# First expert layer: norm, router and choice of tokens put per batch between the steps of the next batch's softmax attention

## The chip, the cores and the metric

The kernel runs on one core of one Trainium2 chip. The metric is the device time of one execution in microseconds (us). Engines: PE (TensorE), DVE (VectorE), ACT (ScalarE), POOL (GpSimd) and SP, which here only issues DMAs.

## What is computed

Four batches of 1024 tokens with 128 channels go through softmax attention, an expert layer, a linear attention and the same expert layer again, each with a norm ahead of it and added to its input:

```python
x = x + attn_a(layernorm(x))          # 16 heads of 64, causal softmax
x = x + ffn(layernorm(x))             # 64 experts, 6 per token
x = x + attn_b(layernorm(x))
x = x + ffn(layernorm(x))

def ffn(x):
    scores = sigmoid(x @ router_weight.T)
    _, top_idx = top_k(scores + expert_bias, 6)
    probs = top_scores / sum(top_scores)
    # the first CAP = 48 tokens of each expert, in order of the token's number
    xs = zeros((E * CAP + 1, h)).at[slot].set(x[token_of])
    y = gelu(xs @ w1) @ w2            # per expert
    out = zeros((t, h)).at[token_of].add(y[slot] * pair_w)
    return out + gelu(x @ sw1.T) @ sw2.T        # the shared expert
```

A token's row and its weights go to a table in HBM, from which the rows of the chosen tokens are gathered. Which 48 tokens an expert takes is known only when all four batches have been through the router.

## The kernel before

`attention_a` works through 32 pairs of heads, 8 per batch, one after the other (pair 0 to 7 of batch 0, then of batch 1, and so on). A pair has 8 steps, one for each block of 128 queries; step i handles (i+1) x 128 keys, so steps grow. In a step, for each of the two heads h, PE makes the scores in the PSUM bank `S[h]` (L422, high and low part of K, and the causal mask L425), DVE takes their maximum (L666), ACT the exponentials with the row sum (L579). One step later PE turns the probabilities (L442), DVE copies head 0's from PSUM and ACT head 1's (L643, L555), and another step later PE multiplies them with V (L455). Each step also makes one eighth of the next pair's projections in bank `G` (L387, L390, L394), which ACT or DVE empties. Roundings of Q and K for the next pair are done by ACT in steps 2, 4 and 6 (L538) and by DVE in steps 3, 4 and 5 (L303 for Q, L304 for K); POOL makes the low parts from them (L711, L718) and has to be done before the next pair begins. In step 2 PE turns the inverted row sums of the pair before into `S[h]`'s second half (L465), DVE scales that pair's output with them (L651), and in steps 4 and 5 the output projection is added to `YT` (L611). Every engine works through a list in fixed order, written out by these loops, and waits on semaphores; scores of step i+1 wait for the exponentials of step i of the same head.

After the last pair the projected output is turned back and added to X (L512, L701). Then the first expert layer runs alone: `layernorm` for all four batches (L140 to L151), `router`, in which each batch of 8 tiles is normalised (L977, POOL), turned (L865), multiplied with the router's weights (L874), scored (L944), ranked (L1014 to L1028), and turned into a row of keys per expert (L1045). Tokens are then chosen for all batches at once: six rounds of an 8-fold maximum and a replacement over 128 x 2048 keys (L1057, L1058), six more over 64 x 96 (L1063, L1064), a table of slots (L923, L1067 to L1070). PE and ACT run the shared expert meanwhile (L896, L913, L951, L962), POOL adds it to X (L997), SP loads the expert weights (L845 to L849). `routed` begins with the gathers (L1153).

Of the kernel before, what the change touches and what calls it, by code (L numbers as in the profile page):

```python
# [11 lines left out]
ds = bass.ds  # L12
# [62 lines left out]

def build(nc, x, ident_in, causal_in, wqk_in, wv_in, wu_in, bu_in,
# [3 lines left out]
    with ctx:  # L80
# [13 lines left out]
        attention_a(nc, x, X, XT, mean_var, rstd, shift, ident, ident_in, causal_in, wqk_in, wv_in, wu_in, bu_in)  # L94
        if stop == "a":
            return store(nc, X, out, sem)
        w1 = sb("w1", [P, HE, P])
        w2 = sb("w2", [P, HE, P])
        keylow = sb("keylow", [P, T // 2])
        experts(nc, X, XT, mean_var, rstd, shift, ident, rw_in, eb_in, w1_in, w2_in, w1, w2, keylow, sw1_in, sw2_in,  # L100
                keyrow_in, table, 0, out)
        if stop == "f":
            return store(nc, X, out, sem)
        attention_b(nc, X, mean_var, rstd, shift, ident, wqB_in, wkvB_in, wpB_in, bpB_in, headmask_in)
        if stop == "b":
            return store(nc, X, out, sem)
        experts(nc, X, XT, mean_var, rstd, shift, ident, rw_in, eb_in, w1_in, w2_in, w1, w2, keylow, sw1_in, sw2_in,
                keyrow_in, table, 1, out)
# [51 lines left out]
def transpose_x(nc, X, XT, xb, rstd, shift, ident, ident_loaded, banks):  # L160
# [3 lines left out]
    with ctx:  # L164
# [5 lines left out]
        doubled = ctx.enter_context(nc.semaphore("doubled_a"))  # L170
# [24 lines left out]
        def _(act):  # L195
            for g in range(NG):
                act.wait_ge(turned, g + 1)
                nc.scalar.activation(XT[:, g * GC:(g + 1) * GC], banks[g % R][:, :], ACT.Copy).then_inc(copied, 1)
                if g < N // GC:
                    act.wait_ge(copied, g + 1)  # L200
                    nc.scalar.activation(xb[:, 0, g * GC:(g + 1) * GC], XT[:, g * GC:(g + 1) * GC], ACT.Copy)\
                        .then_inc(doubled, 1)

        @block.gpsimd
        def _(pool):
            pool.wait_ge(copied, N // GC)
            pool.nop(nofuse=True)
            nc.gpsimd.tensor_copy(xb[:, 1, :], XT[:, 0:N])


def attention_a(nc, x, X, XT, mean_var, rstd, shift, ident, ident_in, causal_in, wqk_in, wv_in, wu_in, bu_in):
    ctx = ExitStack()
    with ctx:
# [19 lines left out]
        xb = sb("xb", [P, 2, N])  # L233


        QT = sb("QT", [P, N])
        KT = sb("KT", [P, N])
        Q2 = sb("Q2", [P, 2, 2, N], F32R)
        KH = sb("KH", [P, 2, 2, N], F32R)
        KL = sb("KL", [P, 2, 2, N], F32R)  # L240
# [4 lines left out]
        YT = sb("YT", [P, T])  # L245
# [16 lines left out]
        bias_set = sem("bias_set")  # L262
# [23 lines left out]
        y_added = sem("y_added")  # L286
# [9 lines left out]

        HI, LO = slice(0, HD), slice(HD, P)
# [1346 lines left out]
```

## Time and profile before

| | us |
|---|---|
| three runs, median (lowest to highest) | 1790.71 (1786.07 to 1792.32) |
| the profiled execution | 1790.81 |
| its span, first to last instruction | 1789.0 |
| busy: PE, DVE, ACT, POOL | 1626.2, 1180.3, 894.0, 653.7 |

Durations are taken from the profiled execution; 1.8 us of its time lie around the span. In the profile a line such as L666 is the source line of the kernel before; `<-` separates what an instruction writes from what it reads, numbers of buffers are left out. Matmuls are pipelined and their ends modelled, so neighbours overlap and a busy PE is not PE at its peak. A table in the trace's timeline gives start, duration, engine and line, and in brackets the idle time of that engine just before and what ended it.

### The profile page before, as it was taken

Reading aid. Unit: us, or ns where it says so; the run is one execution under the profiler, and the core shown is the slowest. Engines: PE = TensorE matmul, PEld = TensorE weight load, DVE = VectorE, ACT = ScalarE, POOL = GpSimd, SP = SyncE. Lnnn points to the kernel's source line nnn. Section 1 sums busy time; section 2 is a strip of 40 time slices with the busy share of each in tenths; the row PEclk is TensorE's granted clock in tenths of the full one; section 3 lists DMA queues with packets and bytes.
Section 4 is the critical chain, followed back from the end, with each engine's and each line's share of the span. In section 5 each row is a group of like instructions: output and inputs, shape, how many; then the busy total and the mean of one; then the engine's idle time right before and its main releaser. Section 6 shows DMA issues by size and latency. Waiting matters only on the chain. (4 is left out here: it accounts for less than half of the span.)

```text
span 1789.0 us, 34049 instructions
## 1 busy us (share of the span) xinstructions
PE 1626.2 (91%) x12578; PEld 1261.9 (71%) x12578; DVE 1180.3 (66%) x2306; ACT 894.0 (50%) x1939; POOL 653.7 (37%) x389
## 2 busy tenths in 40 slices
PE   4799999999999999999999999998577996658799
PEld 2577777777777777777777777776455784546577
DVE  5466676667766676667666676666684695568567
ACT  2466666666666666666666666664131102223110
POOL 1543445334443345334443345333427001042700
PEclk8899999999999999999999999999587998958899
DMA  3010000000010000100000000100352000030201
GB/s 82 4 34 17 18 18 18 33 17 18 18 34 18 17 18 17 34 17 18 18 28 23 17 17 18 34 18 1 78 141 51 3 1 9 1 93 9 54 1 47
DMA packets 54429, 49.79 MB, mean 28 GB/s; under 512 B 12160, under 2 KB 49024, under 8 KB 53888
## 3 DMA queue, kind: packets, MB, share of 16 engines
q1 hardware_dynamic: 51968, 42.94, 8.2%
q0 software_dynamic: 2304, 4.72, 1.1%
q8 instruction: 103, 1.69, 0.4%
q14 instruction: 54, 0.44, 0.1%
HBM read 22.48 MB, written 8.39 MB: 17 GB/s over the span
## 5 line engine op out<-in xcount | busy, mean ns | idle before, releaser
L666 DVE TENSOR_REDUCE negmax<-S 128x1 f32<-128x640 f32 (+7 forms) x512 | 386.3, 754 | 273.3 <-PE S L425 254.1
L579 ACT ACTIVATE probs<-S,negmax 128x640 f32<-128x640 f32 (+7 forms) x512 | 379.4, 741 | 346.3 <-DVE negmax L666 339.7
L442 PEld LDWEIGHTS TP<-ident,probs 128*128 128x128 f32 x2320 | 257.3, 141 | 149.2 <-issue 93.9
L718 POOL TENSOR_TENSOR KL<-KT,KH 64x1024 fp32r<-64x1024 f32 x132 | 321.5, 2436 | 107.7 <-ACT KH L538 91.9
L442 PE MATMUL TP<-ident,probs 128*128 128x128 f32 x2320 | 355.8, 281 | 4.9 <-ACT PT L555 1.1
L455 PE MATMUL O<-PT,V 128*64 128x128 f32 x4668 | 313.1, 279 | 0.0
L422 PE MATMUL S<-KH,Q 128*128 128x512 f32 (+3 forms) x768 | 302.0, 393 | 11.1 <-POOL KL L718 11.1
L643 DVE COPY PT<-TP 128x512 f32<-128x512 f32 (+3 forms) x386 | 203.2, 554 | 132.4 <-PE TP L442 128.8
L711 POOL TENSOR_TENSOR Q<-QT,Q 64x1024 fp32r<-64x1024 f32 x66 | 156.5, 2371 | 360.6 <-ACT Q L538 338.1
L455 PEld LDWEIGHTS O<-PT,V 128*64 128x64 f32 x4668 | 250.9, 137 | 20.5 <-issue 5.6
L422 PE MATMUL S<-KL,Q 128*128 128x512 f32 (+3 forms) x768 | 256.2, 346 | 0.0
L555 ACT ACTIVATE PT<-TP 128x512 f32<-128x512 f32 (+3 forms) x386 | 173.4, 485 | 71.9 <-PE TP L442 71.9
L422 PEld LDWEIGHTS S<-KH,Q 128*128 128x128 f32 x768 | 147.4, 192 | 27.7 <-issue 12.7
L422 PEld LDWEIGHTS S<-KL,Q 128*128 128x128 f32 x768 | 146.6, 191 | 11.1
L387 PE MATMUL G<-xb,wqk 128*128 128x512 f32 x264 | 145.9, 635 | 3.7 <-PEq L164 1.5
L725 POOL COPY rinv_wide<-rinv 128x1024 f32<-128x1024 f32 x33 | 34.4, 1042 | 237.3 <-DVE rinv L655 237.3
L425 PE MATMUL S<-causal,ident_bf 128*128 128x128 bf16 x512 | 117.9, 230 | 0.0
L579 ACT ACTIVATION_READ_ACCUMULATOR probs<-S,negmax 128x1 f32 x512 | 99.4, 194 | 0.0
L425 PEld LDWEIGHTS S<-causal,ident_bf 128*128 128x128 bf16 x512 | 49.2, 96 | 61.4 <-issue 55.8
L1296 DVE TENSOR_SCALAR hot_f<-keylow,slot_key_f 128x512 fp32r<-128x512 f32 x192 | 80.4, 482 | 1.9 <-PE acc_f L1200 1.4
L394 PE MATMUL G<-wv,xb 128*128 128x128 f32 x528 | 75.2, 286 | 1.4 <-ACT KT L519 0.7
L1230 PE MATMUL late_f<-hot_f,yh_f 128*128 128x512 f32 x192 | 76.1, 396 | 0.0
(174 smaller groups left out, 2112.7 us busy)
## 6 DMA issues: line engine op xcount, KB each, us to landing
xb<-XT SPq DMA_DIRECT2D x32, 512.0 KB, 3.4
wqk<-wqk_in SPq DMA_DIRECT2D x32, 128.0 KB, 2.1
table<-xn_f SPq DMA_DIRECT2D x8, 512.0 KB, 4.0
w<-w_in SPq DMA_DIRECT2D x8, 512.0 KB, 8.1
wu<-wu_in SPq DMA_DIRECT2D x33, 64.0 KB, 2.9
X<-x_in SPq DMA_DIRECT2D x4, 512.0 KB, 6.0
keyrow_f<-keyrow_in SPq DMA_DIRECT2D x4, 512.0 KB, 6.0
table<-weights_f SPq DMA_DIRECT2D x8, 256.0 KB, 2.6
```

Source lines behind the costliest of these rows:

```text
L387: last = nc.tensor.matmul(G[:, :], wqk[:, par, "qk".index(kind), :], xb[:, par, cols], start=True, stop=True)
L422: nc.tensor.matmul(S[h][:, a * P:b * P], Q2[:, u, h, i * P:(i + 1) * P], part[:, u, h, a * P:b * P], start=part is KH, stop=part is KL and ...
L425: nc.tensor.matmul(S[h][:, i * P:(i + 1) * P], ident_bf[:, :], causal[:, :], start=False, stop=True).then_inc(scores_ready, 1)
L442: last = nc.tensor.transpose(TP[n % 2][:, (k - a) * P:(k - a + 1) * P], probs[:, h, pi % 2, k * P:(k + 1) * P], ident[:, :])
L455: last = nc.tensor.matmul(O[OWN[h], (pi % GT) * P:(pi % GT + 1) * P], V[:, pu, k, h * HD:(h + 1) * HD], PT[:, h, pi % 2, k * P:(k + 1) * P ...
L555: nc.scalar.activation(PT[:, 1, pi % 2, a * P:b * P], TP[(m + r) % 2][:, 0:(b - a) * P], ACT.Copy).then_inc(pt_act, 1)
L579: nc.scalar.activation(probs[:, h, i % 2, 0:w], S[h][:, 0:w], ACT.Exp, bias=negmax[:, i % 2, h:h + 1], accum_out=rowsum[:, u, i, h:h + 1]) ...
L643: nc.vector.tensor_copy(PT[:, 0, pi % 2, a * P:b * P], TP[r % 2][:, 0:(b - a) * P])\
L666: nc.vector.tensor_reduce(out=negmax[:, i % 2, h:h + 1], in_=S[h][:, 0:(i + 1) * P], op=ALU.max, axis=AX.X, negate=True).then_inc(max_read ...
L711: nc.gpsimd.tensor_tensor(Q2[OTHER[h], par, h, :], QT[OWN[h], :], Q2[OWN[h], par, h, :].bitcast(F32), ALU.subtract).then_inc(q_split, 1)
L718: nc.gpsimd.tensor_tensor(KL[rows, par, h, :], KT[OWN[h], :], KH[OWN[h], par, h, :].bitcast(F32), ALU.subtract).then_inc(k_split, 1)
L1296: nc.vector.tensor_scalar(hot2(i), keylow[:, b * GC:(b + 1) * GC], slot_key[:, 1, n:n + 1], None, ALU.is_equal).then_inc(hot2_ready, 1)
```

## The change

The first expert layer loses its own `layernorm` and `router`; a class `Route` does their steps for one batch at a time, inside `attention_a`. For batches 0, 1 and 2 the steps are placed between those of the next batch's 8 pairs: in the code `r` is the number of the pair within its batch and `i` the step, and each call stands behind what the engine does in that step anyway. Batch 3 is handled behind the last pair, with the shared expert for all batches. The choice of tokens is made per batch over 128 x 512 keys and merged with the list kept so far (64 x 144). `YT` holds two batches in place of four, the copies of the input for the projections and their 32 DMAs go (PE reads `XT`), and the expert weights lie where the high and low parts of Q and K were, so that they are loaded after the last scores. The second expert layer keeps `layernorm` and `router` as they were.

```diff
-    tag = f"f{layer}"
-    layernorm(nc, X, mean_var, rstd, shift, tag)
...
+    def dve_stats(self, dve, b):
+        if b:
+            dve.wait_ge(self.stat_step, 2 * BT * b)
+        for k in range(BT):
+            self.nc.vector.bn_stats(self.stats[:, k, :], self.X[:, b * BT + k, :]).then_inc(self.stat_step, 1)
...
+    def act_std(self, act, b):
+        act.wait_ge(self.var_ready, b + 1)
+        r = self.rstd[:, self.tiles(b)]
+        self.nc.scalar.activation(r, r, ACT.Sqrt).then_inc(self.std_ready, 1)
...
+    def pool_normalise(self, pool, b):
+        pool.wait_ge(self.shift_ready, b + 1)
...
+            t = b * BT + k
+            self.nc.gpsimd.tensor_scalar(self.xn[:, k, :], self.X[:, t, :], self.rstd[:, t:t + 1], self.shift[:, t:t + 1],
+                                         ALU.mult, ALU.add).then_inc(self.normed, 1)
...
+    def pe_turn_x(self, pe, b, banks):
+        for h in range(2):
+            pe.wait_ge(self.normed, BT * b + GT * (h + 1))
+            for k in range(GT):
+                last = self.nc.tensor.transpose(banks[h][:, k * P:(k + 1) * P], self.xn[:, h * GT + k, :], self.ident[:, :])
+            last.then_inc(self.turned, 1)
...
+    def act_copy_x(self, act, b, banks):
+        for h in range(2):
+            act.wait_ge(self.turned, 2 * b + h + 1)
+            at = b * N + h * GC
+            self.nc.scalar.activation(self.XT[:, at:at + GC], banks[h], ACT.Copy).then_inc(self.xt_copied, 1)
...
+    def pe_logits(self, pe, b, bank):
+        pe.wait_ge(self.xt_copied, 2 * (b + 1))
+        for k in range(BT):
+            at = b * N + k * P
+            last = self.nc.tensor.matmul(bank[:, k * E:(k + 1) * E], self.XT[:, at:at + P], self.rw[:, :],
+                                         start=True, stop=True)
+        last.then_inc(self.logits_ready, 1)
...
+    def dve_pick(self, dve, r):
+        found = self.first[:, r * 8:(r + 1) * 8]
+        self.link(dve, self.nc.vector.max(found, self.keys[:, :]))
+        self.link(dve, self.nc.vector.match_replace(self.keys[:, :], found, self.keys[:, :], -1.0))
...
+            for h in range(2):
+                sp.dma_start(keylow[h * E:(h + 1) * E, :], keyrow_in[:, 0:T // 2]).then_inc(w_loaded, 16)
+            for c in range(B):
+                m = slice(c * HE // B, (c + 1) * HE // B)
+                sp.dma_start(w1[:, m, :], w1_in.rearrange("m p f -> p m f")[:, m, :]).then_inc(w_loaded, 16)
+                sp.dma_start(w2[:, m, :], w2_in.rearrange("m p c -> p m c")[:, m, :]).then_inc(w_loaded, 16)
+            route.sp_store_x(sp, B - 1)
+            route.sp_store_w(sp, B - 1)
...
+            def route_products(pe, pair):
+                b, r = pair // PAIRS - 1, pair % PAIRS
+                if b >= 0 and r == 1:
+                    turn_y(b, FREE)
+                elif b >= 0 and r == 3:
+                    route.pe_turn_x(pe, b, FREE)
+                elif b >= 0 and r == 4:
+                    route.pe_logits(pe, b, FREE[0])
+                elif b >= 0 and r == 5:
+                    route.pe_turn_mask(pe, b, FREE[0])
...
+            def route_banks_read(pe, pair):
+                b, r = pair // PAIRS - 1, pair % PAIRS
+                if b >= 0 and r == 1:
+                    pe.wait_ge(x_added, 2 * b + 2)
+                elif b >= 0 and r == 3:
+                    pe.wait_ge(route.xt_copied, 2 * b + 2)
+                elif b >= 0 and r == 4:
+                    pe.wait_ge(route.scored, b + 1)
+                elif b >= 0 and r == 5:
+                    pe.wait_ge(route.keys_ready, b + 1)
...
+            turn_y(B - 1, LAST)
+            pe.wait_ge(x_added, 2 * B)
+            route.pe_turn_x(pe, B - 1, LAST)
+            route.pe_logits(pe, B - 1, LAST[0])
+            pe.wait_ge(exp_ready, EXP0 + 2 * BT * NP)
+            pe.wait_ge(ot_scaled, 2 * NP + 2)
+            pe.wait_ge(pt_dve, ONE + NP * EV_PAIR + ev_count(-1))
+            pe.wait_ge(pt_act, ONE + NP * EV_PAIR + ev_count(-1))
+            shared_first(0)
+            shared_first(1)
+            shared_second(0)
+            shared_first(2)
+            shared_second(1)
+            route.pe_turn_mask(pe, B - 1, LAST[1])
+            for q in range(2, NG):
+                if q + 1 < NG:
+                    shared_first(q + 1)
+                shared_second(q)
+            pe.wait_ge(route.scored, B)
+            route.pe_slots(pe, LAST[0])
...
+            def route_act(pair, i):
+                b, r = pair // PAIRS - 1, pair % PAIRS
+                if b >= 0 and r == 1 and i == 7:
+                    route.act_std(act, b)
+                elif b >= 0 and r == 3 and i == 1:
+                    route.act_copy_x(act, b, FREE)
+                elif b >= 0 and r == 4 and i == 1:
+                    route.act_score(act, b, FREE[0])
...
+            def route_dve(pair, i):
+                b, r = pair // PAIRS - 1, pair % PAIRS
+                if b < 0:
+                    return
+                if r == 1 and i == 1:
+                    join(b, FREE)
+                elif r == 1 and i == 2:
+                    route.dve_stats(dve, b)
+                elif r == 1 and i == 3:
+                    route.dve_aggr(dve, b)
+                elif r == 1 and i == 4:
+                    route.dve_var(dve, b)
+                elif r == 2 and i == 1:
+                    route.dve_shift(dve, b)
+                elif r == 4 and i == 2:
+                    route.dve_bias(dve, b)
+                elif r == 4 and i in (3, 4):
+                    route.dve_top(dve, b, i - 3)
+                elif r == 4 and i in (5, 6):
+                    route.dve_drop(dve, b, i - 5)
+                elif r == 4 and i == 7:
+                    route.dve_mask(dve, b)
+                elif r == 5 and i == 1:
+                    route.dve_keys(dve, b, FREE[0])
+                elif r == 5 and i >= 2:
+                    route.dve_pick(dve, i - 2)
+                elif r == 6 and i == 1:
+                    route.dve_total(dve, b)
+                elif r == 6 and i == 2:
+                    route.dve_lists(dve)
+                elif r == 6 and i >= 3:
+                    route.dve_merge(dve, i - 3)
+                elif r == 7 and i == 1:
+                    route.dve_merge(dve, 5)
+                elif r == 7 and i == 2:
+                    route.dve_keep(dve)
...
+            def route_pool(pair):
+                b, r = pair // PAIRS - 1, pair % PAIRS
+                if b >= 0 and r == 2:
+                    route.pool_normalise(pool, b)
+                elif b >= 0 and r == 5:
+                    route.pool_chosen(pool, b)
+                elif b >= 0 and r == 6:
+                    route.pool_weights(pool, b)
```

What moves, on ACT, in steps 1 and 2 of pair 4 of batch 1 (`scores_f` is the router's, `OT` the attention's output, `wide` the rounded Q and K); before:

```order
L579 ACTIVATE probs,rowsum<-S,negmax 128x256
L555 ACTIVATE PT<-TP 128x128
L564 ACTIVATE OT<-O 128x512
L579 ACTIVATE probs,rowsum<-S,negmax 128x384 x2
L555 ACTIVATE PT<-TP 128x256
L538 ACTIVATE Q<-QT 64x1024
```

and in the changed kernel:

```order
L936 ACTIVATE probs,rowsum<-S,negmax 128x256
L903 ACTIVATE PT<-TP 128x128
L204 ACT_TABLE_LOAD
L204 ACTIVATE scores_f<-S 128x512
L921 ACTIVATE OT<-O 128x512
L936 ACT_TABLE_LOAD
L936 ACTIVATE probs,rowsum<-S,negmax 128x384 x2
L903 ACTIVATE PT<-TP 128x256
L886 ACTIVATE wide<-QT 64x1024
```

A sigmoid has come in, with a load of its table ahead of it and one of the exponential's table behind it. The same stands at the end of pair 1 with a root (L153).

On DVE, steps 2 and 3 of pair 5 of batch 1, where two rounds of the choice come in; before:

```order
L651 TENSOR_TENSOR OT<-S,OT 128x512 x2
L666 TENSOR_REDUCE negmax<-S 128x1
L643 COPY PT<-TP 128x384
L666 TENSOR_REDUCE negmax<-S 128x1
L303 CAST Q<-QT 64x1024
L666 TENSOR_REDUCE negmax<-S 128x1
```

and in the changed kernel:

```order
L1044 TENSOR_TENSOR OT<-S,OT 128x512 x2
L287 MAX first_f<-keys_f 128x8
L288 MATCH_REPLACE keys_f<-first_f,keys_f 128x512
L1105 TENSOR_REDUCE negmax<-S 128x1
L1036 COPY PT<-TP 128x384
L1105 TENSOR_REDUCE negmax<-S 128x1
L287 MAX first_f<-keys_f 128x8
L288 MATCH_REPLACE keys_f<-first_f,keys_f 128x512
L561 CAST wide<-QT 64x1024
L1105 TENSOR_REDUCE negmax<-S 128x1
```

A round stands ahead of the maximum of the next step, and one ahead of the rounding of Q, on which POOL waits.

On PE behind the last pair, where before came the turn of all four batches and then the router:

```order
L674 MATMUL G<-OT,wu 128x512 x2
L749 MATMUL G<-ident,YT 128x128 x4
L749 MATMUL O<-ident,YT 128x128 x4
L182 MATMUL G<-ident,xn_f 128x128 x4
L182 MATMUL O<-ident,xn_f 128x128 x4
L195 MATMUL G<-rw,XT 128x64 x8
L778 MATMUL S<-XT,sw 128x512 x4
L788 MATMUL TP<-sw,probs 128x128 x8
L778 MATMUL S<-XT,sw 128x512 x2
L788 MATMUL TP<-sw,probs 128x128 x8
L275 MATMUL O<-ident,mask_f 128x128 x4
```

One batch is turned, normalised and scored there; the turn of its mask (L275) stands behind the first two of the shared expert's eight parts (L778, L788), and the table of slots (L310) behind the last.

## Rows read from the trace of the kernel before

**Rows 1.** Windows: busy time per engine, then granted clock (1.00 is 2.4 GHz)

```profile
200.00:600.00 400.00, 398.87 (x3439) 307.31 (x3438) 267.27 (x404) 261.79 (x589) 167.30 (x76) 1.00 0.06 21
1276.00:1306.00 30.00, 18.60 (x96) 16.83 (x96) 25.45 (x122) 6.00 (x8) 9.12 (x14) 0.50 0.28 79
1309.00:1338.00 29.00, 28.62 (x162) 20.54 (x160) 28.42 (x25) 13.73 (x17) 8.90 (x7) 1.00 0.79 191
```

**Rows 2.** Timeline from the last attention output to the first gather: start, duration

```profile
1246.06 0.69 DVE L696 TENSOR_TENSOR YT<-G,YT 128x512 f32<-128x512 f32 x1 [1.28 <-PE G L390]
...
1263.52 6.95 POOL L977 TENSOR_SCALAR xn_f<-X,rstd,shift 128x128 f32<-128x128 f32 x16
...
1270.24 3.67 PE L874 MATMUL lg_f<-rw_f,XT 128*128 128x64 f32 x16 [1.11 <-ACT XT L935]
...
1306.23 5.08 PE L896 MATMUL tp_f<-XT,sw_f 128*128 128x512 f32 x8
...
1337.65 0.60 ACT L962 ACTIVATE shared_out_f<-so_f 128x512 f32<-128x512 f32 x1 [0.76 <-PE so_f L913]
...
1340.92 4.44 PE L923 MATMUL st_f<-ident,placed_f 64*128 64x8 f32 x20 [3.30 <-DVEq L1065]
...
1347.50 1.88 POOL L1153 DMA_INDIRECT rows_f<-table,gather_idx_f  x1 [7.79 <-SPq L1075]
```

**Rows 3.** Timeline of the same stretch, DVE's steps

```profile
1252.49 1.65 DVE L140 BATCH_NORM_STATS2 stats_f<-X 128x6 f32<-128x128 f32 x8 [0.96 <-PEq L736]
...
1275.58 1.11 DVE L1018 MAX8 top_f<-biased_f 128x8 f32<-128x64 f32 x8
...
1278.55 0.69 DVE L1028 TENSOR_TENSOR mask_f<-marked_f,biased_f 128x512 bf16<-128x512 f32 x1
...
1308.30 2.29 DVE L1057 MAX8 first_f<-keys_f 128x8 f32<-128x2048 f32 x1
...
1313.02 2.30 DVE L1057 MAX8 first_f<-keys_f 128x8 f32<-128x2048 f32 x1
...
1337.04 0.25 DVE L1063 MAX8 placed_f<-both_f 64x8 f32<-64x96 f32 x1
...
1337.68 0.25 DVE L1063 MAX8 placed_f<-both_f 64x8 f32<-64x96 f32 x1
```

**Rows 4.** Groups by line and shape, DVE, 200 to 600 us; behind the bar busy, then idle before

```profile
L666 DVE TENSOR_REDUCE negmax<-S 128x1 f32<-128x1024 f32 x22 | 26.9, 1224 | 23.5 <-PE S L425 23.5
...
L666 DVE TENSOR_REDUCE negmax<-S 128x1 f32<-128x640 f32 x22 | 18.0, 819 | 0.3
...
L666 DVE TENSOR_REDUCE negmax<-S 128x1 f32<-128x512 f32 x22 | 15.1, 685 | 0.0
...
L666 DVE TENSOR_REDUCE negmax<-S 128x1 f32<-128x384 f32 x22 | 12.1, 552 | 23.7 <-PE S L425 23.7
```

**Rows 5.** Timeline of one pair (it begins near 793.4), DVE

```profile
809.01 1.80 DVE L303 CAST Q<-QT 64x1024 fp32r<-64x1024 f32 x1
...
815.93 0.89 DVE L643 COPY PT<-TP 128x512 f32<-128x512 f32 x2 [0.51 <-PE TP L442]
...
818.44 0.69 DVE L304 CAST KH<-KT 64x1024 fp32r<-64x1024 f32 x1
```

**Rows 6.** Timeline of the same pair, POOL

```profile
807.89 2.37 POOL L711 TENSOR_TENSOR Q<-QT,Q 64x1024 fp32r<-64x1024 f32 x1 [9.78 <-ACT Q L538]
...
818.99 2.38 POOL L718 TENSOR_TENSOR KL<-KT,KH 64x1024 fp32r<-64x1024 f32 x1 [0.43 <-POOL KL L718]
```

**Rows 7.** Timeline of the same pair, ACT and PE at step 2's begin

```profile
802.37 0.28 ACT L555 ACTIVATE PT<-TP 128x128 f32<-128x128 f32 x1 [1.14 <-PE TP L442]
...
803.50 0.60 PE L465 MATMUL S<-ident,rinv_wide 128*128 128x128 f32 x4
```

**Rows 8.** Timeline ahead of the first pair, ACT

```profile
45.42 1.28 ACT L544 ACT_TABLE_LOAD   x1
46.72 0.20 ACT L544 ACTIVATE exp_warm<-ident 128x1 f32<-128x1 f32 x1
```

## What the change is predicted to do

> **What bounds the kernel now.** I read the windows first, to see which engine each stretch leans on, then the timeline of the stretch that the change dissolves, then the groups by shape inside the attention, where its work goes. The stretch runs from the end of the last output (L696, 1246.06 + 0.69 = 1246.75) to the first gather at 1347.50 [rows 2]: 100.75 us in which one engine waits for another, with PE at half clock for much of it [rows 1]. The attention is the opposite: between 200 and 600 us PE counts as busy for 398.87 of 400 us [rows 1], and as matmul ends are modelled, that alone does not say that nothing else matters. The groups by shape do. DVE's maximum takes 22 instances per shape in those 11 pairs. Before the 384-wide ones (step 2) DVE stood idle 23.7 us, before the 1024-wide ones (step 7) 23.5, before the 512 and 640-wide ones (steps 3 and 4) 0.0 and 0.3 [rows 4]. So in steps 2 to 5 of every pair DVE is as full as PE, and in the other steps it has some 2.1 us to spare per pair and place (23.7 / 11). An operation put into DVE at the end of step 1, 6 or 7 costs nothing up to that; one put in at the end of steps 2 to 5 is paid.
>
> **What is removed.** After the change one batch, not four, is left behind the last pair. From 1246.75: turn and add to X about 2.1 (two adds like the 0.69 of L696, and the turns between them); statistics 1.65 [rows 3] and under 2 for the small steps behind them (between 1252.49 [rows 3] and 1263.52 [rows 2] four batches have 11.03, less 4 x 1.65 that is 4.4 for all of them), to 1252.4. POOL normalises 16 tiles in 6.95 [rows 2], 8 in 3.5, to 1255.9. Turning and copying the second half, an estimate of 1.7 from copies of 0.60 and turns at half clock, to 1257.6; the router's product 3.67 [rows 2] at half clock, to 1261.2. Then PE does the shared expert, which before took from 1306.23 to 1337.65 [rows 2], 31.4 us, with DVE beside it; 0.5 for the mask's turn, to 1293.1. DVE is ready sooner. The ranking of a batch takes 1275.58 to 1278.55 [rows 3], so its mask is there near 1266.6; PE turns it near 1271.8, behind two parts of the shared expert. A round over 2048 keys takes 4.72 (1308.30 to 1313.02), over 96 it takes 0.64 (1337.04 to 1337.68) [rows 3]; along that line 512 keys are 1.51 and 144 are 0.74. Six of each, 1.2 for the sums of weights and 0.4 for copies end near 1288, 5 us before the shared expert, which is therefore the tail's bound. The slots' table took 4.44 at half clock [rows 2, 1]; directly behind full-clock work I take 2.2, to 1295.3 (4.4 would be the other end). From its end to the first gather before: 1347.50 - 1345.36 = 2.1. The gather comes at 1297.5, **50.0 us sooner** (47.8 with the slow table; at most 55 if the shared expert ran faster). The store of the last tiles waits on SP behind ten loads of weights, but those begin with the last scores and the tail is longer than they are: 0.
>
> **What the attention pays, per batch, three times.** PE: router's product 3.67 / 2 = 1.83 at full clock, since 16 instructions at 0.50 take 0.23 each [rows 2, 1]; 20 turns at the same 0.115 are 2.3. They stand at the end of step 0, where DVE waits for PE: **4.1**, paid in full.
>
> DVE in steps 2 to 5. Pair 1: statistics 1.65, aggregate and variance about 0.9. Pair 4: bias 0.7, maxima two times 0.6 (half of 1.11 and a wait), a replacement half 0.9 ((1278.55 - 1276.69) / 2) [rows 3]. Pair 5: four rounds of 1.51. Pair 6: 0.4 and three times 0.74. Pair 7: 0.2. Together 14.3. Steps 1, 6 and 7 take the rest (join, keys, sums, the other rounds) for nothing. Not all of the 14.3 is paid. The rounding of Q takes 1.80 at 809.01 although K's, of the same size, takes 0.69 [rows 5]: it starts inside POOL's subtraction of 807.89 to 810.26 and ends 0.55 behind that [rows 6]. If DVE comes later, it finds POOL done and needs 0.69, so up to 1.2 us put in at steps 2 and 3 come back (with a gap of 0.1 before). Pair 1 pays 2.4 - 1.1 = 1.3, pair 4 1.3 - 1.1 = 0.2, pair 5 3.0 - 1.2 = 1.8, pairs 6 and 7 nothing. Step 4 has 0.51 idle before the copy at 815.93 [rows 5]. In step 5 the same collision appears where it was not: K's rounding at 818.44 ends just as POOL starts its next subtraction at 818.99, for 2.38 [rows 5, 6]. In pairs 4, 5 and 6 it comes 0.9 to 2.5 later, meets that subtraction and ends near 822 instead of 819.13; 1.2 to 1.4 of that reach PE after what is idle behind it. Three times 1.3 = 3.9. Sum **7.2**; bounds 0 (all covered) and 14.3 (all paid, nothing returned).
>
> ACT: in pair 4 the table's load 1.28 and the sigmoid 0.60 [rows 8, 2] stand behind the copy that ends at 802.65, and PE, which must not overwrite the scores' bank, wants it at 803.50 [rows 7]; 802.65 + 1.88 + 0.05 is 1.1 too late, and the exponential's table load behind it delays step 2 by another 0.2: 1.3. In pair 3 two copies of 0.60 in the same place: 0.4. In pair 1 root and two loads, 2.8, fall on the change of pairs, where ACT is idle otherwise: 0.35. Sum **2.05**; bounds 0 and 7.2 (1.28 + 0.60 + 1.28, 1.2 and 2.8 all paid).
>
> POOL's part (normalise 3.5, two products) falls between widening and the first subtraction, where it idles 9.78 us [rows 6]: 0. The 32 DMAs that go were waited for by nobody in these rows: 0. Ahead of the first pair nothing on the path to the first scores moves: 0, give or take 1.
>
> **Sum.** 3 x (4.1 + 7.2 + 2.05) = 40.0 paid against 50.0 saved: -10 on the profiled execution's 1790.81, which is the runs' median 1790.71 within 0.1. **1781 us.** A measurement of this kernel tells some 0.3%, 5.4 us, from no change.
>
> **A rule against it.** An activation followed its table load after 1.30 us [rows 8], so I price a switch at 1.28. The Trainium skill, ScalarE: Activation LUTs, section What ACT_TABLE_LOAD costs, gives 1283 ns for the load and adds a drain of 1380 ns. By the rows a batch pays 2.05 on ACT; by the page four switches would bring 5.5 us more of ACT time per batch, part of it idle. The trace bears out the first number and shows nothing of the second, as its only load in the attention stands behind an idle engine's last copy.
>
> **The rivals.**
> - *DVE pays everything.* The rounding of Q is slow wherever it stands, steps 2 to 5 give nothing back, and PE has no slack. Then 3 x (4.1 + 14.3 + 2.05) = 61 against 50: **1802 us**, slower. It decides from the point where DVE's paid part exceeds 50.0 / 3 - 4.1 - 2.05 = 10.5 per batch. For it: idle of 0.0 and 0.3 [rows 4]. Against: the 1.1 us between the two roundings [rows 5]. Chance 0.15.
> - *DVE is covered.* PE is the true bound with its 398.87 of 400 [rows 1], and the exponentials have time: only 4.1 and the ACT waits count, 3 x 6.15 = 18 against 50: **1759 us**. Against: rows 4 again. Chance 0.13.
> - *A table switch costs as much again.* If each of the four holds ACT for 2 x 1.28, the sigmoid comes 1.3 later and the exponential behind it 1.3 later still (2.6), and at the change of pairs the first exponential reaches the next scores too late by 2.6: 3 x 5.2 = 15.6 more, **1797 us**. Chance 0.08.
> - *The tail does not shrink as said.* POOL adds the shared expert's parts only after the weights, ACT's two buffers stop, and PE with them; or the shared expert stays at half clock. 10 us less saved: **1791 us**, no change. Chance 0.10.
> - My forecast has the rest, 0.54, with a range of its own from 1770 to 1792.
>
> **How the numbers follow.** Faster by over 0.3% (under 1785.4): 0.44 of my case (four fifths) and the covered one, 0.57. Within: the rest of my case, most of the last rival, half of the third, 0.25. Slower: 0.18. The range 1762 to 1800 leaves out the covered case's lower half and the upper half of the first rival.
>
> **What would show it.** Right: first gather near 1297 plus the 40 us by which the attention's end moves, so near 1337; steps 2 to 5 of pair 5 of batches 1 to 3 longer by some 3 us, and the rounding of Q there 0.7 us, not 1.8; K's second rounding 1.8 to 2.5 in pairs 4 to 6; pairs 2 and 7 as long as before; PE's gap in pair 4 before the turn of the reciprocals near 1.2; the shared expert ending after the last merge round. Wrong: pairs 1, 4 and 5 longer only by PE's few turns (covered), or longer by the full 2.6, 2.9 and 6.0 (all paid); a gap of 2.6 behind a table load; the slots' table waiting on DVE rather than on the shared expert.

## The result, and the profile after

| | before | after |
|---|---|---|
| median of four runs each (lowest to highest), us | 1789.93 (1786.07 to 1792.32) | 1769.01 (1765.99 to 1771.72) |
| span of the profiled execution, us | 1789.0 | 1763.8 |

The ratio of after to before is 0.9887, 95% interval 0.9871 to 0.9902: 20.9 us faster by the medians. The prediction said 10 us faster, 1781.0; the time lies inside its range (1762 to 1800), and the gain is twice what was forecast.

First the windows of after, columns as in [rows 1]: one inside the attention, two in the tail.

```profile
200.00:600.00 400.00, 394.55 (x3405) 303.83 (x3404) 274.45 (x472) 260.68 (x582) 166.78 (x83) 1.00 0.03 8
1275.00:1290.00 15.00, 7.53 (x33) 6.07 (x34) 4.14 (x22) 3.33 (x6) 3.45 (x8) 0.58 0.54 147
1290.00:1318.00 28.00, 28.00 (x159) 20.25 (x158) 19.10 (x70) 13.39 (x16) 10.12 (x9) 0.98 0.04 10
```

Then the timeline from the last output of the attention to the first gather, put together from the answers per engine, to be laid beside [rows 2].

```profile
1274.06 0.69 DVE L992 TENSOR_TENSOR YT<-G,YT 128x512 f32<-128x512 f32 x1 [1.28 <-PE G L674]
...
1285.63 3.68 PE L195 MATMUL G<-rw,XT 128*128 128x64 f32 x16 [0.69 <-ACT XT L189]
1289.10 1.17 PE L778 MATMUL S<-XT,sw 128*128 128x512 f32 x1
...
1314.84 0.28 DVE L297 MATCH_REPLACE8 both_f<-placed_f,both_f 64x144 f32<-64x144 f32 x1
...
1318.68 2.40 PE L310 MATMUL G<-ident,placed_f 64*128 64x8 f32 x20
...
1324.05 1.89 POOL L1620 DMA_INDIRECT rows_f<-table,gather_idx  x1 [3.32 <-SPq L1542]
```

The stretch is 1324.05 - 1274.75 = 49.3 us where before it took 100.75. The first gather, forecast near 1337, came at 1324.05. The stretch's middle is as forecast: the logits wait for the normalised tiles, the shared expert (L778, L788) starts 14.35 behind the last output, and the merge ends at 1315.12, 3.6 us ahead of the shared expert, which is what the slots' table (L310) waits for.

The attention pays for it. A pair before lasts 36.73 us. In after the first maxima of pairs 4, 5, 6 and 7 of batch 1 stand further apart, and those of batch 2 as well:

```profile
499.61 0.29 DVE L1105 TENSOR_REDUCE negmax<-S 128x1 f32<-128x128 f32 x1 [1.39 <-PE S L709]
540.19 0.29 DVE L1105 TENSOR_REDUCE negmax<-S 128x1 f32<-128x128 f32 x1 [0.80 <-PE S L709]
579.74 0.29 DVE L1105 TENSOR_REDUCE negmax<-S 128x1 f32<-128x128 f32 x1
617.27 0.29 DVE L1105 TENSOR_REDUCE negmax<-S 128x1 f32<-128x128 f32 x1 [0.84 <-DVE both_f L297]
```

That is 40.58, 39.55 and 37.53. DVE's maximum can itself be late where a pair begins, so the steps are better measured on PE, from the causal-mask matmul (L425, now L709) of one step's first head to that of the next. In us, after less before (the mean of eight pairs), the same to 0.02 in batches 1, 2 and 3:

| pair of the batch | what it got | steps 0, 1, 2 | 3 | 4 | 5 | 6 | 7 | sum |
|---|---|---|---|---|---|---|---|---|
| 1 | turn of Y, statistics, root | 0.88, 0, 0 | 1.05 | 0 | -0.1 | 0.06 | 0 | 1.88 |
| 3 | turn of X, two copies | 0.88, 0, 0.21 | 0 | 0 | 0 | 0 | 0 | 1.08 |
| 4 | logits, sigmoid, ranking | 1.79, 0, 1.41 | 0 | 0 | -0.15 | 0.16 | 0.65 | 3.85 |
| 5 | turn of the mask, six rounds | 0.44, 0, 0 | 1.03 | 0 | 0.49 | 0.79 | 0 | 2.76 |
| 6 | lists, five merges | 0, 0, 0 | 0 | 0 | 0 | 0.14 | 0.65 | 0.80 |
| 0, 2, 7 | the rest | 0.07 | 0 | 0 | 0 | 0 | 0 | 0.06 |

10.43 per batch, 31.3 for three, where the prediction had 13.35 and 40.0. In step 0 stands PE's own work, 3.99 in all (forecast 4.1). In step 2 of pair 4 stands the sigmoid. The timeline of ACT there:

```profile
510.40 1.28 ACT L204 ACT_TABLE_LOAD   x1
511.69 0.60 ACT L204 ACTIVATE scores_f<-S 128x512 f32<-128x512 f32 x1
512.19 0.59 ACT L921 ACTIVATE OT<-O 128x512 f32<-128x512 f32 x1
512.80 1.28 ACT L936 ACT_TABLE_LOAD   x1
514.09 0.58 ACT L936 ACTIVATE probs<-S,negmax 128x384 f32<-128x384 f32 x1
```

and PE, which waits 0.93 for the bank (forecast 1.2):

```profile
512.34 0.66 PE L797 MATMUL S<-ident,rinv_wide 128*128 128x128 f32 x4 [0.93 <-ACT scores_f L204]
```

The rest is DVE's. In pair 4, K's second rounding does meet POOL's subtraction, as forecast, and takes 2.26 us instead of 0.69; the maximum of step 6 comes behind it. First DVE, then POOL:

```profile
528.37 2.26 DVE L562 CAST wide<-KT 64x1024 fp32r<-64x1024 f32 x1
530.55 1.08 DVE L1105 TENSOR_REDUCE negmax<-S 128x1 f32<-128x896 f32 x1
```

```profile
525.19 4.88 POOL L1173 TENSOR_TENSOR wide<-KT,wide 64x1024 fp32r<-64x1024 f32 x2 [2.96 <-ACT wide L886]
```

The two subtractions end at 530.07; the rounding begins inside the second and ends 0.56 behind it. But steps 5 and 6 of that pair are together no longer than before. What comes of the late maximum shows in step 7, which is 0.65 longer, in PE's wait:

```profile
535.59 0.95 PE L726 MATMUL TP<-ident,probs 128*128 128x128 f32 x7 [0.48 <-ACT PT L903]
```

In pair 5 the rounding comes so late that the second subtraction, which ends at 569.56, is nearly over; it takes 0.99. DVE, then POOL:

```profile
567.61 0.69 DVE L287 MAX8 first_f<-keys_f 128x8 f32<-128x512 f32 x1
...
568.41 0.68 DVE L288 MATCH_REPLACE8 keys_f<-first_f,keys_f 128x512 f32<-128x512 f32 x1
569.12 0.99 DVE L562 CAST wide<-KT 64x1024 fp32r<-64x1024 f32 x1
```

```profile
564.68 4.88 POOL L1173 TENSOR_TENSOR wide<-KT,wide 64x1024 fp32r<-64x1024 f32 x2 [2.87 <-ACT wide L886]
```

What that pair pays, DVE's rounds ahead of the maxima, stands in three waits of PE, one for the exponentials and two for ACT's copies of the probabilities:

```profile
557.08 0.87 PE L706 MATMUL S<-wide 128*128 128x512 f32 x4 [0.80 <-ACT probs L936]
...
563.75 0.74 PE L726 MATMUL TP<-ident,probs 128*128 128x128 f32 x5 [0.59 <-ACT PT L903]
...
569.51 0.85 PE L726 MATMUL TP<-ident,probs 128*128 128x128 f32 x6 [0.71 <-ACT PT L903]
```

### The profile page after: what moved, and what is told of

It is laid out like the page before. It is cut to its first block and busy times, and to the rows that moved or that the text cites. A ratio compares the mean times of both kernels' runs of the same rounds, so it can differ in the third digit from the quotient of the medians.

```text
span 1763.8 us, 34044 instructions
## 1 busy us (share of the span) xinstructions
PE 1609.9 (91%) x12558; PEld 1245.4 (71%) x12558; DVE 1184.4 (67%) x2430; ACT 906.9 (51%) x1953; POOL 656.8 (37%) x393
## 5 line engine op out<-in xcount | busy, mean ns | idle before, releaser
L706 PE MATMUL S<-wide 128*128 128x512 f32 (+3 forms) x1536 | 400.0, 368 | 16.4 <-POOL wide L1173 11.5
L1173 POOL TENSOR_TENSOR wide<-KT,wide 64x1024 fp32r<-64x1024 f32 x132 | 321.5, 2436 | 109.1 <-ACT wide L886 93.0
L1166 POOL TENSOR_TENSOR wide<-QT,wide 64x1024 fp32r<-64x1024 f32 x66 | 156.5, 2372 | 357.1 <-ACT wide L886 328.2
L706 PEld LDWEIGHTS S<-wide 128*128 128x128 f32 x1536 | 252.6, 191 | 46.3 <-issue 22.7
L670 PE MATMUL G<-XT,wqk 128*128 128x512 f32 x264 | 145.7, 634 | 3.7 <-PEq L416 1.5
L709 PE MATMUL S<-causal,ident_bf 128*128 128x128 bf16 x512 | 117.8, 230 | 0.0
L709 PEld LDWEIGHTS S<-causal,ident_bf 128*128 128x128 bf16 x512 | 49.1, 96 | 61.4 <-issue 55.8
L1763 DVE TENSOR_SCALAR hot_f<-keylow,slot_key 128x512 fp32r<-128x512 f32 x192 | 80.4, 484 | 1.9 <-PE acc_f L1667 1.5
L678 PE MATMUL G<-wv,XT 128*128 128x128 f32 x528 | 75.2, 286 | 1.4 <-ACT KT L867 0.7
L1697 PE MATMUL late_f<-hot_f,yl_f 128*128 128x512 f32 x192 | 74.8, 390 | 0.0
L1754 DVE TENSOR_SCALAR hot_f<-keylow,slot_key 128x2048 fp32r<-128x2048 f32 x48 | 62.2, 1303 | 15.9 <-PE acc_f L1667 14.0
```

Of the source, the lines that this page charges most:

```text
L670: last = nc.tensor.matmul(G[:, :], wqk[:, par, "qk".index(kind), :], XT[:, batch * N + half * GC:batch * N + (half + 1) * GC], start=True, ...
L706: nc.tensor.matmul(S[h][:, a * P:b * P], Q2[:, u, h, i * P:(i + 1) * P], part[:, u, h, a * P:b * P], start=part is KH, stop=part is KL and ...
L709: nc.tensor.matmul(S[h][:, i * P:(i + 1) * P], ident_bf[:, :], causal[:, :], start=False, stop=True).then_inc(scores_ready, 1)
L1166: nc.gpsimd.tensor_tensor(Q2[OTHER[h], par, h, :], QT[OWN[h], :], Q2[OWN[h], par, h, :].bitcast(F32), ALU.subtract).then_inc(q_split, 1)
L1173: nc.gpsimd.tensor_tensor(KL[rows, par, h, :], KT[OWN[h], :], KH[OWN[h], par, h, :].bitcast(F32), ALU.subtract).then_inc(k_split, 1)
L1697: last = nc.tensor.matmul(late[b][:, :], part[:, n, :], hot2(b * NS + n), start=n == 0 and part is yh, stop=n == NS - 1 and part is yl)
```

## The experiments

The theories: **A**, the prediction's, that work put into DVE at the end of steps 2 to 5 is paid but for what Q's rounding gives back, and that a rounding which meets the subtraction costs 1.3. **B**, formed on the profile of after: PE issues the scores of a step well after the exponentials of the same head one step before are done. In the trace of before that margin, from the end of an exponential to the next step's scores, is 0.7 us for the first head in steps 3 and 4, 1.4 in step 5, 2.2 to 2.4 in steps 6 and 7; DVE may be late by it for nothing. Steps 3 and 7 of one pair, 808.36 to 809.07 and 827.43 to 829.86:

```profile
807.67 0.69 ACT L579 ACTIVATE probs<-S,negmax 128x512 f32<-128x512 f32 x1
809.07 0.48 PE L422 MATMUL S<-KH,Q 128*128 128x512 f32 x1
...
826.31 1.12 ACT L579 ACTIVATE probs<-S,negmax 128x1024 f32<-128x1024 f32 x1 [0.23 <-DVE negmax L666]
829.86 0.30 PE L422 MATMUL S<-KH,Q 128*128 128x128 f32 x1
```

**1. A price list.** One piece of extra work per pair in the kernel before, in pair r at the end of step r: 0.69, 1.4 and 2.8 us on DVE in batches 0, 1 and 2, a root on ACT in batch 3.

```diff
+                        if i == (2 * j + u) % PAIRS:
+                            for m in range({0: 1, 1: 2, 2: 4, 3: 0}[(2 * j + u) // PAIRS]):
+                                nc.vector.max(extra[:, 2 * j + u, m, :], X[:, 4 * m:4 * (m + 1), :])
...
+                        if (2 * j + u) // PAIRS == 3 and i == (2 * j + u) % PAIRS:
+                            nc.scalar.activation(root[:, 2 * j + u, :], ident[:, 0:1], ACT.Sqrt)
```

> The kernel before, with work added that nobody waits for. In pair r of each batch it stands at the end of step r: in batch 0 one maximum over 128x512 on DVE (0.69 us), in batch 1 two (1.4), in batch 2 four (2.8), in batch 3 one root on ACT, with two table loads (2.8). The price is the length of that pair less 36.73. Theory A, the prediction's: what is put into DVE at the end of steps 2 to 5 is paid, less 1.1 that Q's rounding gives back in step 3, and in step 5 K's rounding is pushed into POOL's subtraction for 1.3 more. For 0.69, 1.4 and 2.8 that is 0, 0.3 and 1.7 at step 2; the same at step 3; 0.2, 0.9 and 2.3 at step 4; 2.0, 2.7 and 4.1 at step 5; steps 0, 1, 6 and 7 cost 0, 0 and at most 0.7. Theory B: what counts is the time between the end of an exponential and the scores of the same head one step later, in the trace of before 0.7 in steps 3 and 4, 1.4 in step 5, 2.2 to 2.4 in steps 6 and 7. DVE may be late by that much for nothing. Then 0, 0.6 and 2.0 at step 2; 0, 0 and 1.0 at step 3; 0, 0 and 0.9 at step 4; 0, 0 and 0.5 to 2.5 at step 5; 0 elsewhere. The root by B: nothing at step 7, 0.4 to 0.8 at steps 0, 1, 3, 5 and 6, 1.4 at step 4 and 2.1 at step 2; if a load held ACT for twice 1.28, 2.6 more at each but step 7.

Measured on PE as above, the pair's length less 36.73:

| at the end of step | 0 | 1 | 2 | 3 | 4 | 5 | 6 | 7 |
|---|---|---|---|---|---|---|---|---|
| DVE 0.69 | - | 0 | 0 | 0.03 | 0 | 0.82 | 0 | 0 |
| DVE 1.4 | 0 | 0 | 0.54 | 0.09 | 0.79 | 0.82 | 0 | 0 |
| DVE 2.8 | 0 | 0 | 3.24 | 1.25 | 1.78 | 0.81 | 0 | 0 |
| ACT, root with two loads | 0.60 | 0.84 | 2.28 | 0.81 | 1.62 | 1.10 | 0.38 | - |

The prices add up to 17.8; the one run took 1809.29, 19.8 more than the median of before. A is far off at step 5 (2.0, 2.7 and 4.1 expected). B is right to 0.1 for 0.69 at steps 2, 3 and 4 and for 1.4 at steps 2 and 3, and low by 0.3 to 1.2 for 2.8 there; at step 5, where it had 0 for the two smaller pieces, it misses a price of 0.8 that does not depend on the size. That is the collision. It is also behind the 0.79 for 1.4 at step 4 (0 by B): there the same rounding, in step 5, comes 0.58 later than in before and takes 2.59. A's 0.9 comes near that by luck, since A had no collision there. The root costs what B says to 0.2, 0.3 more than B's highest at step 5, and nowhere the 2.6 more of a doubled load; its price at step 7 was not measured. DVE in pair 5, then POOL:

```profile
266.50 0.68 DVE L689 MAX8 extra<-X 128x8 f32<-128x512 f32 x1
267.20 2.60 DVE L306 CAST KH<-KT 64x1024 fp32r<-64x1024 f32 x1
269.72 1.08 DVE L670 TENSOR_REDUCE negmax<-S 128x1 f32<-128x896 f32 x1
```

```profile
264.37 4.88 POOL L725 TENSOR_TENSOR KL<-KT,KH 64x1024 fp32r<-64x1024 f32 x2 [2.87 <-ACT KH L540]
```

An operation of 0.68 delays the rounding into the second subtraction, and it takes 2.60. Behind pieces of 1.4 and 2.8 it starts later and ends at the same point of the pair, as the subtraction does:

```profile
563.91 1.99 DVE L306 CAST KH<-KT 64x1024 fp32r<-64x1024 f32 x1
```

```profile
866.03 0.82 DVE L306 CAST KH<-KT 64x1024 fp32r<-64x1024 f32 x1
```

In the pair of the smallest piece 0.67 of the 0.82 stands in step 7, where PE waits, and not for scores:

```profile
274.76 0.96 PE L444 MATMUL TP<-ident,probs 128*128 128x128 f32 x7 [0.47 <-ACT PT L557]
```

So a late maximum makes the exponentials late, these the copies of head 1's probabilities that follow them on ACT, and PE's next turn waits for the copies. Of a lateness of 2.1 (the maximum at 269.72 is 27.88 behind the pair's first, and 27.88 and 27.89 behind the larger pieces; without a piece it is 25.74), 0.8 arrives.

At step 2 the 2.8 cost more than themselves, 3.24. Step 3 is 1.88 longer, near B's 2.0, and behind PE's wait there the granted clock was 0.55 for 3.8 us, at half for most of them; two products that take 1.08 in before took 1.93, and step 4 is 1.65 longer. From 66 to 740 us and from 744.3 to 1250 the clock was 1.00.

```profile
739.72 0.47 PE L424 MATMUL S<-KH,Q 128*128 128x512 f32 x1 [1.65 <-ACT probs L581]
...
740.50 1.93 PE L392 MATMUL G<-OT,wu 128*128 128x512 f32 x2
```

```profile
740.50:744.30 3.80, 3.80 (x13) 2.41 (x12) 1.82 (x4) 1.50 (x5) 2.35 (x1) 0.55 0.02 4
```

**2. No copies of the input.** The kernel before, with PE reading `XT`; the second copies and the 32 DMAs gone.

```diff
-                if g < N // GC:
-                    act.wait_ge(copied, g + 1)
-                    nc.scalar.activation(xb[:, 0, g * GC:(g + 1) * GC], XT[:, g * GC:(g + 1) * GC], ACT.Copy)\
-                        .then_inc(doubled, 1)
...
-                    sp.dma_start(xb[:, u, :], XT[:, ds(batch * N, N)]).then_inc(pair_loaded[u], 16)
```

> The kernel before, with one part of the change alone: PE reads XT for the projections, so the second copy on ACT, the one on POOL and the 32 DMAs of the input's copies go. The prediction priced this at 0, give or take 1. By the trace of after, whose first scores start at 52.35 where before had 53.62 and whose first pair takes 39.33 where before took 41.28, it is worth 1.3 ahead of the first scores, and 2.0 more in the first pair if that comes with the earlier start; if those 2.0 come from the removed fill of YT or from chance, the first pair stays near 41.3.

One run took 1788.01, beside 1789.45 (1786.24 to 1791.88) for seven of before. The first maximum came at 53.95 (before 54.51, after 53.19), and the first pair took 39.17. But in the price list, whose start is that of the kernel before, the first pair also took 39.17, and its first maximum came at 55.72. Experiments 5 and 6, which begin as after does, took 41.16 and 41.46. So the 2.0 us by which the first pair of after is shorter are no part of the change. They go with the clock: from 52 to 64 us, in before, in the price list and in after, the granted clock was 0.53, 0.75 and 0.86.

```profile
52.00:64.00 12.00, 9.70 (x55) 7.73 (x56) 2.13 (x5) 2.00 (x6) 7.09 (x4) 0.53 0.00 1
```

```profile
52.00:64.00 12.00, 7.94 (x57) 5.90 (x58) 3.01 (x7) 2.77 (x8) 8.17 (x5) 0.75 0.01 1
```

```profile
52.00:64.00 12.00, 10.41 (x93) 8.01 (x93) 3.17 (x8) 4.22 (x12) 5.83 (x4) 0.86 0.01 1
```

The start itself varies by more than an us between executions, so that the copies' own worth, 0.6 by this run, can't be told from 0.

**3. Another tail.** After, with the first products (L778) of two of the shared expert's eight parts on PE while batch 3 is normalised.

```diff
-            pe.wait_ge(x_added, 2 * B)
-            route.pe_turn_x(pe, B - 1, LAST)
-            route.pe_logits(pe, B - 1, LAST[0])
...
             shared_first(0)
             shared_first(1)
+            pe.wait_ge(x_added, 2 * B)
+            route.pe_turn_x(pe, B - 1, LAST)
+            route.pe_logits(pe, B - 1, LAST[0])
             shared_second(0)
```

> The kernel after, with the tail in another order: PE does two first halves of the shared expert while batch 3 is normalised, and the other parts from the logits on; ACT does their two activations behind the root; POOL adds the first part before it multiplies the weights. If the shared expert, which the prediction names as the bound of the tail, is what the slots' table waits for, its earlier start brings the table from 1318.7 to near 1314 and the first gather from 1324.05 to near 1319.3, 4.8 us sooner. The rival: table loads between root, activation and sigmoid delay the ranking, and the merge becomes the bound at 1315 or later, for a gain of at most 3.

Median 1765.62 (1764.83 to 1766.34); ratio to before 0.9867, 0.9847 to 0.9886. The stretch to the first gather is 45.65 instead of 49.3, 3.65 shorter, between the 4.8 expected and the rival's 3. The shared expert was the bound and still is (the merge ends 3.6 us ahead of the table): its end moved by less than its start. PE had been idle 2.81 us ahead of the turn of the normalised tiles, and the logits ran at half clock again, granted 0.50 from 1285 to 1288.5, as did most of the first part's second products (L788), 3.09 where the later ones take 1.95:

```profile
1285.08 3.67 PE L195 MATMUL G<-rw,XT 128*128 128x64 f32 x16 [0.69 <-ACT XT L189]
1288.55 3.09 PE L788 MATMUL TP<-sw,probs 128*128 128x128 f32 x16
```

```profile
1285.00:1288.50 3.50, 3.42 (x16) 3.42 (x17) 0.00 (x0) 1.31 (x2) 0.00 (x0) 0.50 0.34 103
```

**4. K's roundings first.** After, with DVE's inserted steps behind the roundings in steps 4 and 5.

```diff
-                        route_dve(2 * j + u, i)
+                        if i not in (4, 5):
+                            route_dve(2 * j + u, i)
                         if i in PART_DVE:
...
+                        if i in (4, 5):
+                            route_dve(2 * j + u, i)
```

> The kernel after, with DVE's two roundings of K ahead of the inserted steps in steps 4 and 5 instead of behind them. In pairs 4 and 6 the second rounding then starts about when POOL's subtraction does, or before, and not inside it; in pair 5 it starts inside. Theory A, the prediction's: a rounding that meets the subtraction costs 1.3 per pair, so pairs 4 and 6 become 1.3 shorter each (40.57 to 39.3 and 37.54 to 36.8) and pair 5 1.3 longer. Theory B: the exponentials of steps 6 and 7 end 2.2 to 2.4 before the scores that wait for them, and that takes up most of the collision: pairs 4 and 6 change by 0.7 at most, the 0.65 by which their step 7 is longer than before, and pair 5 by less than 0.7.

On PE pair 4 went from 3.85 to 2.94 above before, pair 6 from 0.80 to 0.00, pair 5 from 2.76 to 4.39. In pair 4 the rounding now slips in ahead of the subtraction, in pair 5 it no longer does:

```profile
528.17 0.75 DVE L562 CAST wide<-KT 64x1024 fp32r<-64x1024 f32 x1
...
567.64 2.37 DVE L562 CAST wide<-KT 64x1024 fp32r<-64x1024 f32 x1
570.04 0.70 DVE L287 MAX8 first_f<-keys_f 128x8 f32<-128x512 f32 x1
```

0.9 and 0.8 saved (A 1.3, B at most 0.7), 1.6 lost (A 1.3, B under 0.7) in pair 5, where a round of 1.51 stands behind the late rounding. Where nothing follows it, the collision's price is that of the price list, between the two theories. One run took 1770.32, no sign of a gain or loss: the three differences nearly cancel, 0.2 per batch.

**5. Spread.** After, with DVE's pieces where the price list has 0 or little, and the sigmoid at the change from pair 4 to 5. Five of batch 2's six merges come into the tail by it, between the steps of batch 3.

```diff
+                (5, 1): [route.dve_bias, lambda dve, b: route.dve_top(dve, b, 0)],
+                (5, 3): [lambda dve, b: route.dve_top(dve, b, 1)],
+                (5, 6): [lambda dve, b: route.dve_drop(dve, b, 0), lambda dve, b: route.dve_drop(dve, b, 1)],
+                (5, 7): [route.dve_mask],
+                (6, 1): [lambda dve, b: route.dve_keys(dve, b, FREE[0]), lambda dve, b: route.dve_pick(dve, 0)],
...
+                elif b >= 0 and r == 4 and i == 7:
+                    route.act_score_kept(act, b)
```

> The kernel after, with DVE's steps put where the price list found room (ends of steps 0, 1, 6 and 7, and up to 1.4 us at step 3), spread over pairs 1 to 7 and the next batch's pair 0, and with the sigmoid at the change from pair 4 to pair 5, from a copy of the logits, so that PE's bank is free early. The work is the same but for that copy (0.6 on ACT, three times). Theory B with the price list: each piece costs 0, so a batch pays PE's 4.0 and the 0.2 of pair 3, with up to 0.3 more for the sigmoid at the change of pairs: 4.2 to 4.6 where after pays 10.4. Three times 5.9 is 17.7 us: 1769.0 becomes 1751.3. The rival: what is free alone is not free together, since the idle time of one step is what takes up the lateness of the step before; then pairs 5 to 7 pay 1 to 2 us per batch, and the time is 1754 to 1758.

Median 1758.01 (1752.40 to 1758.48), ratio to before 0.9804, 0.9786 to 0.9823; 11.0 below after. By PE a batch pays 5.3 instead of 10.4: PE's 4.0 in step 0, the 0.21 of pair 3, 0.49 in step 1 of pair 5 behind the sigmoid, 0.47 in step 5 of pair 6 behind the sums (1.2 on DVE at step 3), 0.2 elsewhere. That is 15.4 of the 17.7 us expected in the attention. The time fell by less, to the upper end of the rival's range (1754 to 1758), in part by the rival's cause: pairs 5 and 6 pay 0.9 per batch beyond PE's share (1 to 2 expected by it). For the rest, in the profiled executions the tail took 50.35, 1.05 more than in after (the shared expert's first eight products took 5.66 instead of 4.63, at a granted clock of 0.63 instead of 0.77; experiment 4, with after's tail, took 50.07), the first pair took 41.16, as in before, where after had 39.33, and what stands behind the gather took 443.8 instead of 439.8. The kernel before took 1789.79 on the chip that this ran on, and 1789.45 on that of experiments 1 to 4.

**6. Spread, and a tail with less idle PE.** Experiment 5 with the activation of one part ahead of the root, the first part's second products ahead of the turn, batch 3 normalised on DVE.

```diff
             shared_second(0)
+            pe.wait_ge(x_added, 2 * B)
+            route.pe_turn_x(pe, B - 1, LAST)
+            route.pe_logits(pe, B - 1, LAST[0])
             shared_first(2)
...
             gelu(0)
+            route.act_std(act, B - 1)
             gelu(1)
...
+            route.dve_normalise(dve, B - 1)
```

> The same, with the tail reordered further: the first activation of the shared expert ahead of the root, the first second half ahead of the turn of the normalised tiles so that PE is not idle before the logits, the normalisation of batch 3 on DVE instead of POOL, the mask's turn as soon as the mask is there. If PE then keeps full clock, the logits take 1.85 instead of 3.67, the shared expert's last part ends some 8 us sooner than in after and the first gather comes 7.8 us sooner by the same reckoning: 1743.5 beside 1751.3. If the clock stays at half up to the logits, or the ranking becomes the bound, 3 to 5 us: 1746 to 1748.

Median 1745.75 (1740.93 to 1746.12), ratio 0.9739, 0.9722 to 0.9756: 44 us below before, 23 below after (1743.5 expected, 1746 to 1748 by its rival). The stretch to the first gather is 40.64, 8.7 shorter than in after (7.8 expected, 3 to 5 by the rival); the attention pays 5.3 per batch, as in experiment 5. The clock stays at full from the last output on (compare 0.58 above), and the logits take 2.00:

```profile
1262.00:1276.00 14.00, 11.88 (x67) 8.41 (x68) 11.27 (x54) 9.57 (x11) 1.05 (x1) 1.00 0.59 156
```

```profile
1271.68 2.00 PE L205 MATMUL G<-rw,XT 128*128 128x64 f32 x16 [0.69 <-ACT XT L199]
```

## Why the prediction was right in its sign and wrong in its size

- **The tail**: 51.45 us saved, 50.0 forecast; with experiment 4's 50.07 for the same tail it would be 50.7. Shared expert as the bound, rounds of 1.51 and merges of 0.74 (estimated along the line between two sizes) were right; the shared expert ended 43.9 us behind the last output instead of 46.35, and the way from the slots' table to the gather was 3.0 instead of 2.1.
- **PE**: 3.99 per batch, 4.1 forecast, paid in full in step 0 of the pairs that have it.
- **ACT**: 2.05 forecast; 1.41 (1.3 forecast) and 0.21 (0.4) were paid, and the root at the change of pairs, for 0.35, cost nothing. 1.62 in all.
- **DVE, the step that failed**: "1.2 to 1.4 of that reach PE after what is idle behind it. Three times 1.3 = 3.9". In pair 5 the rounding came so late (569.12) that it took 0.99 and hardly met the subtraction; in pairs 4 and 6 it did, for 2.26 and 2.55, and cost 0.9 and 0.8 (experiment 4; 0.8 in experiment 1). So this term measured about 1.7 instead of 3.9, which is 2.2 of the 2.4 by which DVE's sum was too high. The reading behind it was that where DVE has no idle time [rows 4] its lateness is PE's. Before PE stands the margin between exponential and scores, and DVE's idle time in steps 6 and 7 ends what is left. With their collisions DVE's pieces cost 1.00 in pair 1 (1.3 forecast), 0.66 in pair 4 (1.5), 2.32 in pair 5 (3.1) and 0.80 in pair 6 (1.3): 4.8 instead of 7.2. That pair 5 is not further from its forecast is luck: the rounds there cost more than the 1.8 forecast for them, and the collision next to nothing.
- **Its arithmetic** holds but for pair 1: the pieces named there are 2.55, of which the sum used 2.4.
- **Sum**: 8.7 less paid in the attention and 1.45 more saved in the tail are 10.15 of the 10.9 us by which the medians' difference exceeds the forecast. The rest is within what the start and the last stages vary by: behind the gather the eight profiles took 439.8 to 443.8. They make the two profiled spans differ by 25.2 (first maximum 1.3 sooner, first pair 2.0 shorter, 1.7 behind the gather). The prediction's 0, give or take 1, for the prologue is not contradicted: experiment 2 has 0.6.
- **The rivals**: DVE paying everything (14.3 per batch) and DVE covered (0) were both wrong, with 4.8 nearer to the second. Its 1759 rests on 6.15 per batch for PE and ACT, which was 5.6. That the tail would not shrink as said is out: it shrank by more.
- **The table switch**: both activations follow the start of their loads after 1.29 us (510.40 to 511.69, 512.80 to 514.09), and the second load follows the end of the operation ahead of it, 512.78, after 0.02. The Trainium skill, ScalarE: Activation LUTs, section What ACT_TABLE_LOAD costs, gives 1283 ns for the load and a drain of 1380 ns besides: the trace has the load and no place for the drain, and the root's prices of experiment 1 leave no room for twice 1.28 more. That rival is out.
- **The collision itself** was called rightly for pairs 4 and 6, though not for pair 5; the fall of Q's rounding to 0.69 in pair 5 was right too. The Trainium skill, SBUF — State Buffer, section SBUF: two separate sides, describes a port pair of DVE and POOL that one instruction holds to its end, and says that on DVE's side it takes certain modes or two operands in SBUF. The trace agrees: the roundings that meet a subtraction end 0.55 to 0.56 us behind it, while the maximum at 567.61 and the replacement at 568.41 in pair 5, beside POOL, kept their 0.69 and 0.68. Which of the two conditions a rounding meets no run here shows.

## What to carry to other kernels

Where an engine has no idle time, ask next by how much its results are early for whoever bounds the kernel. Here pieces of 0.69 us cost 0.03 or less in every step measured but the one where they pushed a rounding into POOL's subtraction, and one run with a piece of work at each place in turn gave a price list that no share of busy time shows. Work that is moved into a full loop can then be placed by that list; with the same operations and one copy more per batch, that gave 11 us here. Filling the tail's first wait shortened it twice in experiment 6, by the work and by the clock (logits 2.00 instead of 3.68); in experiment 3, which left PE a wait of 2.81, the logits stayed at 3.67.

## What was not expected of the hardware

The end of the rounding does not depend on how late it starts: behind 0.69, 1.4 and 2.8 us in step 5 it took 2.60, 1.99 and 0.82, and the price was 0.82, 0.82 and 0.81. A single wait of 1.65 us inside the attention, where the clock is otherwise 1.00, was followed by 3.8 us at a granted clock of 0.55, and the step behind it was 1.65 longer (experiment 1); behind the waits of 0.48 to 0.93 in pairs 4 and 5 of after it stayed at 1.00. And the first pair comes in two lengths, with no edit that explains it: in five of the eight profiles 39.2 to 39.3 us, at a granted clock of 0.75 to 0.87 from 52 to 64 us, in the other three (the kernel before, and experiments 5 and 6, which begin as after does) 41.2 to 41.5, at 0.53 to 0.60. Experiments 5 and 6 ran on another chip than 1 to 4, and for before and after the chip is not on record, so it is not excluded as a cause. PE had waited some 10 us for POOL's subtractions ahead of it in before as in after.
